# Seven chained blocks for the small layers of a sixteen-layer kernel, with PSUM banks of their own for each half of the tokens

**Profiler page.** One profiled execution on the slowest core, in us unless ns is written; L12 is line 12 of the kernel. 1 busy time (PEld: TensorE's weight loads), 2 busy tenths in 40 slices (PEclk: granted clock), 3 DMA queues, 4 the chain that ended last, 5 costly groups with the idle time before them and its releaser, 6 DMA issues. The chain is left out here.

```text
span 2265.8 us, 30030 instructions; the slowest of 8 cores (2248.8 to 2265.8 us)
## 1 busy us (share of the span) xinstructions
PE 1880.0 (83%) x10678; PEld 926.6 (41%) x10678; DVE 1556.2 (69%) x2357; ACT 1185.3 (52%) x1625; POOL 353.0 (16%) x524
## 2 busy tenths in 40 slices
PE   3677888899878888988878888886888878889888
PEld 2453222366422224744535444451222533435545
DVE  5783899467468983755985556565997568746676
ACT  4873577653337775436534443333777434554344
POOL 1010231100000001001221222030000161113303
PEclk6788899999889999998999999997999999999998
DMA  0002500010020000111211112025000143003202
GB/s 13 1 18 67 152 21 10 1 57 19 1 85 15 16 1 29 47 41 59 93 56 42 34 45 72 0 77 85 15 15 1 33 124 92 20 1 91 61 0 81
DMA packets 104837, 95.87 MB, mean 42 GB/s; under 512 B 52544, under 2 KB 75504, under 8 KB 104176
## 3 DMA queue, kind: packets, MB, share of 16 engines
q1 hardware_dynamic: 104688, 93.95, 15.1%
HBM read 79.98 MB, written 13.43 MB: 41 GB/s over the span
## 5 line engine op out<-in xcount | busy, mean ns | idle before, releaser
L1704 DVE TENSOR_REDUCE a_halves<-a_ring 128x1 f32<-128x512 f32 x720 | 449.7, 684 | 48.5 <-PE a_ring L1490 47.2
L1680 ACT ACTIVATE a_prob<-a_s_ps 128x1024 f32<-128x1024 f32 x384 | 384.6, 1025 | 115.5 <-PE a_s_ps L1537 113.1
L1490 PE MATMUL a_ring<-stacks_k,stacks_q 64*128 64x512 bf16 x720 | 230.3, 394 | 35.4 <-DVE a_halves L1704 35.0
L1537 PE MATMUL a_s_ps<-stacks_q,stacks_k 64*128 64x512 bf16 x768 | 227.5, 393 | 19.5 <-ACT stacks_q L1654 13.5
L1558 PE MATMUL a_o_ps<-a_prob,v 128*9 128x512 f32 x1536 | 204.1, 604 | 18.2 <-ACT a_prob L1680 18.2
L677 ACT ACTIVATE m_held_high<-m_held 128x512 fp32r<-128x512 f32 (+1 forms) x166 | 104.4, 630 | 157.8 <-DVE m_held L847 100.4
L847 DVE TENSOR_TENSOR m_held<-m_held,m_wide 128x512 f32<-128x512 f32 x144 | 142.7, 1019 | 39.3 <-DMA m_wide<-m_in_dram 38.9
L1490 PEld LDWEIGHTS a_ring<-stacks_k,stacks_q 64*128 64x128 bf16 x720 | 55.1, 94 | 248.2 <-DVE a_halves L1704 190.4
L540 POOL TENSOR_TENSOR m_held_low<-m_held,m_held_high 128x512 fp32r<-128x512 f32 (+1 forms) x82 | 125.1, 1540 | 185.3 <-ACT m_held_high L677 185.2
L583 PE MATMUL m_gate_ps<-m_h_high,L_wa_high 128*128 128x512 f32 x240 | 117.9, 491 | 0.7 <-ACT m_gated L663 0.5
L2219 ACT ACTIVATE a_prob<-a_s_ps 128x1024 f32<-128x1024 f32 (+3 forms) x96 | 74.8, 811 | 65.3 <-PE a_s_ps L2095 64.9
(11 more groups left out here) (662 smaller groups left out, 3810.7 us busy)
## 6 DMA issues: line engine op xcount, KB each, us to landing
m_wide<-m_in_dram SPq DMA_DIRECT2D x160, 128.0 KB, 3.1
m_wide<-m_in_dram SPq DMA_DIRECT2D x64, 256.0 KB, 3.5
s_cb<-scan_rows SPq DMA_DIRECT2D x6, 1024.0 KB
s_cb<-scan_rows SPq DMA_DIRECT2D x10, 512.0 KB, 3.7
heads<-i_part SPq DMA_DIRECT2D x12, 384.0 KB, 3.3
heads<-i_part SPq DMA_DIRECT2D x36, 128.0 KB, 3.4
stacks_q<-heads SPq DMA_DIRECT2D x26, 128.0 KB, 2.8
heads<-i_part SPq DMA_DIRECT2D x12, 256.0 KB, 3.3
```

What stands on the lines that cost most here:

```text
L1490: mm = nc.tensor.matmul(bank_of(m)[:, 0:keys], qs[rows, g, pair, q * 128:(q + 1) * 128], ks[rows, g, pair, kh * TB:kh * TB + keys], start= ...
L1537: mm = nc.tensor.matmul(s_ps[:, use % 2, r, off:TB], ks[rows, g, pair, n * 128:(n + 1) * 128], qs[rows, g, pair, half * TB + off:(half + 1 ...
L1680: nc.scalar.activation(prob[:, slot_of[h, n], :, off:TB], s_ps[:, use % 2, :, off:TB], ACT.Exp, scale=SCALE).then_inc(s.s_read, 1)
L1704: V.reduce_max(halves[:, h % 2, kh, at:at + 1], ring[:, use % 3, 0:keys], AX.X).then_inc(s.ring_read, 1)
```

**Starting point.**

- time, median of three runs: 2272.23 us (2271.97 to 2295.73)
- the profiled execution: 2267.49 us
- its span, slowest core: 2265.8 us
- spans of the 8 cores: 2248.8 to 2265.8 us
- PE busy, granted clock: 1880.0 us (83%), 0.928
- DVE busy: 1556.2 us (69%)
- ACT busy: 1185.3 us (52%)
- POOL busy: 353.0 us (16%)
- DMA, mean over the span: 42 GB/s

**Task.**

```python
    x = x + _L0_attn_a_ref(_layernorm(x), ...)      # se1, se2 gates and an output product at its end
    x = x + _L0_ffn_ref(_layernorm(x), ...)         # norm, attention, norm, experts
    x = x + _L0_attn_b_ref(_layernorm(x), ...)      # in-projection, scan, norm, out-projection
    x = x + _L0_ffn_ref(_layernorm(x), ...)
    x = x + _L1_attn_a_ref(_layernorm(x), ...)      # norm, in-projection, causal conv, 3 projections, selective scan, gate
    x = x + _L1_ffn_ref(_layernorm(x), ...)         # experts
    x = x + _L1_attn_b_ref(_layernorm(x), ...)      # norm, in-projection, causal conv, mean gate, out-projection
    x = x + _L1_ffn_ref(_layernorm(x), ...)
    x = x + _L2_attn_a_ref(_layernorm(x), ...)      # the layer below
    x = x + _L2_ffn_ref(_layernorm(x), ...)
    ...                                             # attention, experts, attention, experts, linear attention, experts

    # _L2_attn_a_ref
    h = _ln(x, ln_conv_g, ln_conv_b)
    conv = causal grouped convolution of h, 4 taps
    x = x + conv + conv_b
    h = _ln(x, ln_attn_g, ln_attn_b)
    q, k, v = h @ Wq.T + bq, h @ Wk.T + bk, h @ Wv.T + bv
    scale = jnp.arange(1, S + 1)
    pooled_q = jnp.cumsum(q, axis=1) / scale
    pooled_k = jnp.cumsum(pooled_q * k, axis=1) / scale
    x = x + pooled_k * v
    h = _ln(x, ln_boom_g, ln_boom_b)
    return x + gelu(h @ Wb.T + bb) @ Wu.T + bu
```

**Modification.** A `Chain` collects the parts of several steps, each part with a function for each engine, and runs them in one block with one barrier at its end. Steps wait for each other through semaphores, half by half (`Done` names the semaphore and the value at which a half is ready). Seven chains replace the blocks of these steps:

| chain | steps | blocks before |
|---|---|---|
| A | p10, p20, po0, n1 | 4 |
| D | n2, p2 | 2 |
| E | nb2, po2, n3 | 3 |
| F | n4, p4, c4, pd4, pe4 | 5 |
| G | nb4, ps4, po4, n5 | 4 |
| H | n6, p6, c6, g6, po6, n7 | 6 |
| J | n8, gc8, nb8, p8, m8, nc8, pb8, pu8, n9 | 9 |

The other norms keep a block each. The chain has one PSUM tensor of 8 banks: banks 0 to 3 belong to the first half of the tokens and 4 to 7 to the second. Besides this:

- every norm squares straight from PSUM, and the copy to SBUF on DVE comes after the square;
- a norm with two outputs finishes the first for both halves before the second; in F, H and J the second output comes later still (`apart`), behind the products that need the first;
- in F, the three projections wd1, wc and wb become one product with a padded matrix of 112 columns, taken out of PSUM in three pieces;
- the causal convolution works by halves and writes its result into other tiles than it reads; in H the two gate projections (z) are issued after the convolution's start;
- the pooled mixing works by halves, and two of its multiplications (k and v by the inverse counts) are done by POOL; the reciprocal of the counts is made by halves, one in the grouped convolution and one behind p8;
- products with the zero tile are fewer in the norms and projections and stand in other places (`fill`).

In the listing below, removed lines are not shown, since the functions of before stand above; `...` marks what is left out.

```diff
+class Chain:
+    def __init__(self, nc, ctx, name, con, no=2, nt=1):
+        self.nc, self.name, self.con = nc, name, con
+        self.zero = con.get("zero")
+        self.ps = ctx.enter_context(nc.psum_tensor(f"{name}_ps", [128, 4 * NTB, TB], F32))
+        sb = lambda n, shape: ctx.enter_context(nc.sbuf_tensor(f"{name}_{n}", shape, F32))
+        self.sq, self.std, self.rstd = (sb("sq", [128, NTB, nt, TB]), sb("std", [128, NTB, no, 128]),
+                                        sb("rstd", [128, NTB, no, 128]))
+        self.kept = sb("kept", [128, NTB, TB])
+        self.sb = sb
+        self.parts, self.sems = [], []
+    def semaphores(self, stage, names):
+        s = semaphores(self.nc, stage, names)
+        self.sems += s
+        return s
+    def add(self, part):
+        self.parts.append(part)
+    def fill(self, count, bank):
+        if self.zero is not None:
+            for _ in range(count):
+                self.nc.tensor.matmul(self.ps[:, bank, :], self.zero[:, 0:128], self.zero[:], start=True, stop=True)
...
+def norm(chain, name, src, outs, ready=(), center=True, beside=(), blocks=NTB, idle=0, tail=0, apart=False):
+    nc, con, ps = chain.nc, chain.con, chain.ps
     nt, no = len(src), len(outs)
     SUB = TB // 128
+    eps, warm = chain.sb(f"{name}_eps", [128, no]), chain.sb(f"{name}_warm", [128, no])
+    sq, std, rstd, kept = chain.sq, chain.std, chain.rstd, chain.kept
...
+    def c(k):
+        return ps[:, 4 * k, :]
+    def wide(k):
+        return ps[:, 4 * k + 2:4 * k + 4, 0:TB // 2]
...
+    def spread(pe, n, k):
+        pe.wait_ge(s.rstd, n * blocks + k + 1)
+        if n:
+            pe.wait_ge(s.scaled, (n - 1) * blocks + k + 1)
...
+    def tensor(pe):
+        if center:
+            for k in range(blocks):
+                if idle:
+                    chain.fill(idle, 4 * k + 3)
+                for d in ready:
+                    pe.wait_ge(d.sem, d.at(k))
+                nc.tensor.matmul(c(k), con["center"][:], src[0][:, chunk(k)], start=True,
+                                 stop=True).then_inc(s.centered, 1)
+        chain.fill(3, 4 * blocks - 1)
+        for k in range(blocks):
+            variance(pe, k)
+            if k:
+                chain.fill(3, 4 * blocks - 1)
+        for k in range(blocks):
+            spread(pe, 0, k)
+        if not apart:
+            for n in range(1, no):
+                for k in range(blocks):
+                    spread(pe, n, k)
+        chain.fill(tail, 1)
...
+    def scalar(act):
+        act.wait_ge(s.consts, no)
+        nc.scalar.activation(warm[:], eps[:], ACT.Sqrt)
+        for k in range(blocks):
             if center:
+                act.wait_ge(s.centered, k + 1)
+            for t in range(nt):
+                a = nc.scalar.activation(sq[:, k, t, :], c(k) if center else src[t][:, chunk(k)], ACT.Square)
+            a.then_inc(s.squared, 1)
+        for n, o in enumerate(outs):
+            for k in range(blocks):
+                act.wait_ge(s.var, k + 1)
+                nc.scalar.activation(std[:, k, n, :], ps[:, 4 * k + 1, 0:128], ACT.Sqrt, bias=eps[:, n:n + 1],
+                                     scale=o.get("scale", 1.0)).then_inc(s.std, 1)
+        if not apart:
+            shifts(act, range(no))
+        else:
+            shifts(act, [0])
...
+    def vector(dve):
+        if center:
             for k in range(blocks):
+                dve.wait_ge(s.squared, k + 1)
+                nc.vector.tensor_copy(kept[:, k, :], c(k)).then_inc(s.copied, 1)
+        for n in range(1 if apart else no):
+            invert(dve, n)
+            scale(dve, n)
...
+    if apart:
+        return done, Done(s.std, no * blocks, 0), Part(tensor_rest, vector_rest, scalar_rest)
+    return done
...
+def project(chain, name, src, outs, ready=(), split=(), after=(), width=4, base=0, tail=0):
+    nc, ps = chain.nc, chain.ps
     add = outs[0].get("add", False)
+    s = chain.semaphores(name, "product taken onto")
+    order = []
+    for _, group in itertools.groupby(range(len(outs)), lambda n: str(outs[n].get("func"))):
+        group = list(group)
+        order += [(n, j) for j in range(NTB) for n in group]
+    pieces = [o.get("pieces") or [(0, o["w"][0].shape[-1], o.get("dst"))] for o in outs]
+    takes = list(itertools.accumulate([len(pieces[n]) for n, _ in order]))
+    def bank(n, j):
+        return 4 * j + base + n % width
+    def rows(n):
+        return outs[n]["w"][0].shape[-1]
+    def tensor(pe):
+        for n, j in order:
+            for d in ready:
+                pe.wait_ge(d.sem, d.at(j))
+            if n >= width:
+                pe.wait_ge(s.taken, takes[order.index((n - width, j))])
+            w = outs[n]["w"]
+            for k in range(len(src)):
+                mm = nc.tensor.matmul(ps[0:rows(n), bank(n, j), :], w[k], src[k][0:w[k].shape[0], j * TB:(j + 1) * TB],
+                                      start=(k == 0), stop=(k == len(src) - 1))
+            mm.then_inc(s.product, 1)
+        if tail:
             pe.wait_ge(s.taken, 1)
+            chain.fill(tail, bank(*order[0]))
...
+    def scalar(act):
+        for m, (n, j) in enumerate(order):
+            o = outs[n]
+            bias = o["bias"] if o.get("bias") is not None else 0.0
+            act.wait_ge(s.product, m + 1)
+            for at, count, dst in pieces[n]:
+                nc.scalar.activation(dst[0:count, j * TB:(j + 1) * TB], ps[at:at + count, bank(n, j), :],
+                                     o.get("func", ACT.Identity), bias=bias).then_inc(s.taken, 1)
...
+def causal_conv(chain, name, tiles, results, weight, shift, ready):
+    nc, ps = chain.nc, chain.ps
     nt, taps = len(tiles), 4
+    s = chain.semaphores(name, "first chain summed done")
+    units = [(k, t) for k in range(NTB) for t in range(nt)]
+    def scalar(act):
+        for k, t in units:
+            act.wait_ge(ready[t].sem, ready[t].at(k))
+            tok = slice(k * TB, (k + 1) * TB)
+            nc.scalar.activation(results[t][:, tok], tiles[t][:, tok], ACT.Identity, bias=shift[:, t:t + 1],
+                                 scale=weight[:, t, taps - 1:taps]).then_inc(s.first, 1)
+    def vector(dve):
+        for u, (k, t) in enumerate(units):
+            dve.wait_ge(s.first, u + 1)
+            for m in range(1, taps):
+                begin, end = max(k * TB, m), (k + 1) * TB
+                v = nc.vector.scalar_tensor_tensor(
+                    out=results[t][:, begin:end], in0=tiles[t][:, begin - m:end - m],
+                    scalar=weight[:, t, taps - 1 - m:taps - m], in1=results[t][:, begin:end],
+                    op0=ALU.mult, op1=ALU.add)
+                if m < taps - 1:
+                    v.then_inc(s.chain, 1)
+                    dve.wait_ge(s.chain, u * (taps - 2) + m)
+            v.then_inc(s.summed, 1)
...
+def grouped_conv(chain, name, h, target, weight, shift, ready, target_ready, between, piece):
+    nc, ps = chain.nc, chain.ps
+    s = chain.semaphores(name, "product taken")
+    def tensor(pe):
+        for j in range(NTB):
+            for d in ready:
+                pe.wait_ge(d.sem, d.at(j))
+            for k in range(4):
+                skip = k if j == 0 else 0
+                mm = nc.tensor.matmul(ps[:, 4 * j, skip:TB], weight[:, 3 - k, :],
+                                      h[:, j * TB - k + skip:(j + 1) * TB - k],
+                                      start=(k == 0), stop=(k == 3), skip_group_check=True)
+            mm.then_inc(s.product, 1)
+            if j == 0:
+                between.tensor(pe)
...
+def pooled_mix(chain, name, q, k, v, target, counts, ready):
+    nc = chain.nc
+    one, sums, mixed, more = (chain.sb(f"{name}_{n}", [128, SEQ]) for n in ("one", "sums", "mixed", "more"))
+    s = chain.semaphores(name, "consts k_over v_over step done")
+    def gpsimd(pool):
+        pool.memset(one[:], 1.0).then_inc(s.consts, 1)
+        for b in range(NTB):
+            tok = slice(b * TB, (b + 1) * TB)
+            pool.wait_ge(counts.s.inverted, b + 1)
+            for tile, d, over in ((k, ready[1], s.k_over), (v, ready[2], s.v_over)):
+                pool.wait_ge(d.sem, d.at(b))
+                nc.gpsimd.tensor_tensor(tile[:, tok], tile[:, tok], counts.inv[:, tok], ALU.mult).then_inc(over, 1)
+    def vector(dve):
+        V = nc.vector
+        dve.wait_ge(s.consts, 1)
+        done = 0
+        for b in range(NTB):
+            tok, last = slice(b * TB, (b + 1) * TB), b * TB
+            dve.wait_ge(ready[0].sem, ready[0].at(b))
+            V.tensor_tensor_scan(sums[:, tok], one[:, tok], q[:, tok], sums[:, last - 1:last] if b else 0.0,
+                                 ALU.mult, ALU.add).then_inc(s.step, 1)
+            dve.wait_ge(s.step, 4 * b + 1)
+            dve.wait_ge(s.k_over, b + 1)
+            V.tensor_tensor(mixed[:, tok], sums[:, tok], k[:, tok], ALU.mult).then_inc(s.step, 1)
+            dve.wait_ge(s.step, 4 * b + 2)
```

(129 more changed lines are left out.)

622 lines of the change are left out of this document (245 added, 377 removed).

**Outcome.** Run time went down by 2.8%.

The changed kernel takes 2217.06 us (median of five runs, 2205.78 to 2235.02). Its ratio to the kernel before, run beside it, is 0.9716, with a 95% interval of 0.9666 to 0.9766: 2.8% faster, or 64.5 us of 2272.23. The kernel before took 2289.77 us beside it (median of five runs, 2271.97 to 2397.52); in some executions the cores of a die run at a lower clock and take longer, and the ratio leaves those out. The forecast of 2194 us was a ratio of 0.966; the measured time lies inside the range of 2160 to 2228.

What follows compares the result with a forecast made beforehand. The prediction took latency, not any engine, to bound the replaced stretches; its gains came to 84 us, less 6 us for lost clock and table loads, giving 2194 us with a range of 2160 to 2228 us.

Steps and rivals of the forecast that it cites:

- What bounds: In the replaced stretches: no engine is the limit, latency bounds them, and what leaves the chain leaves the time.
- A check in the prediction: All seven stretches, 317 us, would shorten by a quarter; DVE's 144 us would fill only 62% of what is left.
- Seams: 33 blocks become 7, so 26 barriers go; at 1.1 us each that saves 29 us.
- Overlap of halves: At the 26 joints the first half enters the next step early, some 1.0 us each, saving 26 us.
- The copy off the norm's path: The copy, 0.69 us, leaves the path of 20 centered norms, saving 14 us.
- Fewer and later products: Products for wc and wb vanish into that for wd1, z products slide under the convolution, saving 11 us.
- The mixing: The pooled mixing loses two multiplications and the longer reciprocal, saving 4 us.
- The clock: Some lost clock from fewer products with zeros, plus ScalarE table loads between steps, costing 6 us together.
- The way to a slower time that was named: PE idling in chains lowers the clock into experts and scans; fixed orders make halves wait; about 2300 us.

**Why the prediction was right in the sum and wrong in several of its terms.**

**The main cause.** The gain comes from the 26 joints between steps: no barrier, and halves that enter the next step one by one. The seven stretches (the time of each chain from its first product to the first product behind it, medians over the cores, one trace of each kernel) took 294.7 us before and 232.2 after. With a block's end and a barrier put back at the 26 joints alone, the kernel took 1.003 (0.997 to 1.009) of the time before, and the seven stretches 307.9 us. With the barriers gone but each step waiting for both halves, they took 263.0. So 45 us hang on the barriers and 31 us on the overlap, each to some 5 us, by which the clock in F alone moved from trace to trace.

**What bounds.** It was said that no engine is the limit there and latency is. That was right: VectorE does 139 to 146 us in these stretches in the kernel before, in the changed one, with the barriers put back and with both halves awaited, while they last from 227 to 311 us (one core of each). A check in the prediction put VectorE at 62% of what would be left; by its own 78 us it is 60% (144 of 317 - 78), and 64% was measured (145.5 of 226.8).

**Seams.** Forecast 29 us, at 1.1 for each of 26; measured 45, 1.7 each. This term was mis-sized. The 0.73 or 1.12 us read from the trace is only the idle time of one engine ahead of its next instruction. The clock is part of the rest: on core 4, F's granted clock was 0.72 with barriers, 0.90 without them but with both halves awaited, and 0.82 in the changed kernel, and TensorE was busy for 35.6, 28.7 and 30.0 us with the same products.

**Overlap of halves.** Forecast 26 us, at 1.0 for each joint; measured 31. This step held.

**The copy off the norm's path.** Forecast 0.69 us in each of 20 norms, 14 us. This is a step that failed: norms in blocks of their own went from 7.8 to 7.5 us. In the trace the square starts earlier, but the variance waits for three products with zeros and begins as late as before (2.53 us after the norm's first product; 2.54 before). Without those zeros it began at 2.00, but the same norm still took 7.3, since the reciprocals then wait for the copies, which moved behind the squares. Two things that were hidden behind the copy became the path.

**Fewer and later products.** Forecast 11 us. With H's two gate projections (z) put ahead of its convolution again, H grew by 4.1 us, by 3.1 on cores with the same clock (forecast 3.6). With wd1, wc and wb as three products again, F took 34.1 us instead of 29.3 at a clock of 1.00: 4.8 us (forecast 7.2, the whole time of their matmuls, of which a part fits into idle time). In the changed kernel's trace five cores lost that again, as the clock fell to 0.60 in the last 15 us of F; in another trace with the same F only two did.

**The mixing.** Forecast 4 us gained; it got 2.4 us longer (10.9 to 13.3). This step failed. Two multiplications went to GpSimd, and VectorE's operations beside them took 1.57 to 2.17 us instead of 0.69 to 1.28. The contention agrees with the Trainium skill, "SBUF — State Buffer", section "Who interferes with whom": a VectorE instruction with two inputs in SBUF contends with a GpSimd instruction that reads SBUF. With the multiplications back on VectorE it took 13.1: the help and the contention nearly cancel. That is still 2.2 more than before: 0.9 of it is an addition of GpSimd that the chain lays beside the mixing, and the halves cost more than the whole (two scans of 1.16 and 1.28 us for one of 2.29, two multiplications of 0.69 for one of 1.23). The reciprocal by halves was part of the term too; one half (3.35 us) now delays the grouped convolution's additions on VectorE, and what that costs was not tested.

**The clock.** Forecast a loss of 6 us, with table loads in it. No run measures this term alone. With barriers back, the changed steps took 13 us more than the steps before, though they have fewer products; the granted clock in G was 0.78 there and 0.94 before, in F 0.74 and 0.92 (medians), and 1 us of the 13 is the mixing (12.0 us there, 10.9 before). That the clock makes up the rest was not shown. In the chains as they are, F lost 5 us by the clock on five cores, in this trace, and the stage behind A 1.5 us.

So the joints gave 21 us more than forecast (76 for 55), and all the rest gave 33 less: it was to give 23 and took 10 (13 in the stretches, less the 3 that the other norms gained). The sum, 62.5 us in the stretches and 3.0 in the other norms, came within a fifth of the forecast 78. That two errors partly cancelled is luck; that the joints are the main cause was right.

The way to a slower time that was named, a low clock carried from the chains into the stages behind, happened in a small form: the attention inputs behind A went from 17.4 to 18.9 us, the clock from 0.96 to 0.85. It ate no more than that on most cores. On four cores an attention stage also became 13 to 20 us longer at a clock of 0.81; one of them is the slowest core, whose span shrank by 52.4 us where the median over the cores shrank by 62.5. Whether the change brought that on is open (last section).

**What to carry to other kernels.**

Where a profile shows many short blocks in which no engine is busy over two thirds of the time, TensorE's products with zeros aside, count the joints: here one was worth 2.9 us (76 us over 26, with the overlap of halves and the clock in it), of which the idle time before the next first instruction showed about 1.1. When an operation is taken off a chain, look at what it hid: the next operations on the other engines, products with zeros, and the place to which the operation itself moved. Work given to GpSimd beside two-input operations of VectorE was paid for on VectorE: 1.6 to 1.7 us instead of 0.69 for a multiplication. And a clock that falls in one trace need not fall in the next: F took 34.2 us and 29.3 (medians) with the same instructions, so a single trace does not settle what a few microseconds of clock come from.

**What the hardware showed that was not expected.**

An attention stage lasts 215 to 222 us on most cores and 228 to 235 on some. The first attention layer's stage, changed kernel, core 1 and then core 3:

```profile
217.90:453.10 235.20, 214.29 (x1317) 52.96 (x1317) 174.51 (x288) 150.76 (x170) 46.78 (x96) 0.82 0.17 45
```

```profile
216.70:432.10 215.40, 188.84 (x1312) 49.83 (x1313) 171.94 (x287) 151.77 (x170) 47.87 (x102) 0.95 0.20 50
```

and a part of the long one on core 1:

```profile
302.00:350.00 48.00, 44.51 (x296) 10.72 (x297) 40.32 (x69) 33.96 (x39) 17.45 (x26) 0.81 0.07 18
```

The granted clock is 0.81 there, neither of the two levels (1.2 and 2.4 GHz, 0.50 and 1.00). It lasts some 130 us, came to neighbouring cores in pairs (0 and 1 in this stage, 2 and 3 in the next such one), and adds 13 to 20 us to a core. The Trainium skill ("TensorE: Matmul & The Clock Gate", Part 1) names such a third state, 13/16 of full speed, set by a peak-current limit for a whole die. The number agrees; that a current limit is its cause no run here shows. That the other two cores of the die stayed out of it, as core 3 here, differs from the page, and the measurement decides. In two traces of the kernel before no attention stage was that long (0 of 32 in the first two attention layers), in the changed kernel 4 of 16, with the barriers put back also 4, with both halves awaited 12, with the products apart and the z products early 8, with the mixing's multiplications back on VectorE 8, and without the zeros 2. That is 38 of 96 for the kernels with the changed steps and none of 32 without, which speaks for a part of the change in it. Against it speaks that both traces of the kernel before had the same clock in other places (some 15 us near the end of the first, 111 and 118 us on two cores of the second), and that four of the six traces come from a chip on which the kernel before, in 13 runs beside them, took 2285.06 to 2404.95 us. So the counts don't settle it.
